# Edge sums on one core: the one-hot matrices of a turn in three pieces, the first of them, with the local numbers, made one turn ahead

## The chip, the core and the metric

The kernel runs on 1 core of one Trainium2 chip. The metric is the device time of one execution in microseconds (us). A core has five engines with a queue of instructions each: TensorE (PE in the rows, PEld for its weight loads), VectorE (DVE), ScalarE (ACT), GpSimd (POOL) and SyncE (SP). Each runs its queue in order, and they wait for each other by semaphores only.

## What is computed

The reference is a chain of four layers on x (128 x 128 x 128, so 16384 nodes with 128 features): a dense graph attention, a sparse one over 524288 edges that picks experts, a graph convolution and a mixture of experts. The change lies in the sparse attention, in these lines:

```python
a_src = (h * att_src).sum(-1)
a_dst = (h * att_dst).sum(-1)
e = leaky_relu(a_src[src] + a_dst[dst], negative_slope=0.2)
ee = exp(e - e_max[dst])
denom = segment_sum(ee, dst, num_segments=M)
...
agg = segment_sum(h[src] * alpha[:, :, None], dst, num_segments=M)
```

h has 16 numbers a node (4 heads of 4), e one number a head. The kernel sums the weights (4) and the weighted rows (16) of all edges of a node together, 20 numbers (`ROW`), and divides afterwards.

## The kernel before: how the edge sums are made

`sums_stage` (L1053) takes the edges after they have been sorted by target. They lie in 768 tiles (`TQ * P`) of 128 units with 8 edges each (`RUN`); every tile belongs to one block of 128 target nodes. A turn takes T = 4 tiles, so there are 192 turns, written as a loop over three turns, since `got`, `hot`, `parts`, `ps_d` and `ps_s` have three buffers each. `msg`, `local` and `turned` have one, and `ps_t` two (of a tile each). A turn's parts run on different engines, and each engine is at a part of another turn:

- GpSimd (`turn`, L1119) gathers the rows of the edges of a turn with four indirect DMAs (L1127), one a tile, into `got`. For turn n + 3 it first waits for `msg_ready` of turn n, as both use the same buffer of `got`.
- VectorE: `localise` (L1241) turns the target of each of the 4096 edges into its number within its block (L1244, 32 numbers a partition, into `local`). It waits for the four gathers (`gathered`) and, by `at_least(dve, s_done, it - 2)`, until the sums of the turn three before are done, since those read the buffer of `hot` that is written next. `one_hot` (L1234) compares these numbers with a row of places (L1237), which gives `hot`, the one-hot matrices of the turn: 32 of 128 x 128, in halves of 16. `messages` (L1248) makes the exponents of a turn (L1251 to L1259) from `ps_d`. `turn` (L1267) multiplies the gathered rows with the weights (L1271), then splits the fp32 products into three bf16 parts together with ScalarE: L1279 takes the high part off, L1284 gives the low one. `add` (L1261) brings the sums of the turn before from `ps_s` into X (L1263).
- TensorE: `turn_hot` (L1135) transposes the 32 one-hot matrices of turn it + 2, tile by tile (L1142, 8 a tile), into the two buffers of `ps_t`, waiting for `hot_ready` (one half of `hot` covers two tiles) and for `t_used`, ScalarE's copy of the tile two before. Then `sums` (L1155) of turn it multiplies `hot` with the parts (L1161, 32 matmuls), and `scores` (L1146) of turn it + 2 reads the transposed matrices (L1151).
- ScalarE (`turn`, L1201): copies the high part (L1207) and the middle part (L1209) of the split, then the four transposed tiles of turn it + 2 out of `ps_t` (L1194), then the exponential of turn it + 1 (L1199, `w_ready`), then the list of sources of a later turn (L1187).

VectorE's order within turn it is: L1271 (waits for `w_ready`), `localise` of turn it + 2, first half of `one_hot`, L1279 (waits for L1207), second half, L1284 (waits for L1209), `messages` of turn it + 1, `add` of turn it - 1. The words for one buffer that is read and written again stand in these lines:

```python
dve.wait_ge(gathered[u], 16 * T * (k + 1))
at_least(dve, s_done, it - 2)
```

Of the kernel before, what the change touches and what calls it, by code (L numbers as in the profile page):

```python
# [19 lines left out]
P = 128  # L20
# [19 lines left out]
RUN = 8  # L40
# [38 lines left out]
def at_least(engine, semaphore, value):  # L79

    if not isinstance(value, int) or value > 0:
        engine.wait_ge(semaphore, value)
# [970 lines left out]
def sums_stage(nc, K, D):  # L1053
# [4 lines left out]
    N = T * RUN  # L1058
# [6 lines left out]
    with ExitStack() as ctx:  # L1065
# [10 lines left out]
        local, adst, both = sb("local", [P, N], BF16), sb("adst", [P, N, HEADS]), sb("both", [P, 2, N, HEADS])  # L1076
# [16 lines left out]
        alive = lambda it: not isinstance(it, int) or 0 <= it <= last  # L1093
# [12 lines left out]
        def turns(body, engine):  # L1106

            for it in range(3):
                body(it, it, 0)
            with engine.Fori(0, TURNS // 3 - 2) as i:  # L1110
                for u in range(3):
                    body(3 * i + 3 + u, u, i + 1)
            for u in range(3):
                body(TURNS - 3 + u, u, TURNS // 3 - 1)

        @block.sync
        def _(sp):
            sp.dma_start(steps[:, :], D["unit_steps"].rearrange("(p t) c -> p (t c)", p=P)).then_inc(loaded, 16)
# [14 lines left out]
        @block.tensor  # L1133
        def _(pe):
            def turn_hot(it, u):  # L1135
                for t in range(T):
                    n = T * it + t
                    if t % 2 == 0:
                        pe.wait_ge(hot_ready, 2 * it + t // 2 + 1)
                    at_least(pe, t_used, n - 1)  # L1140
                    for r in range(RUN):
                        ins = pe.transpose(ps_t[t % 2][:, r, :], hot[u][:, :, t * RUN + r], K.ident_b[:, :])  # L1142
                    ins.then_inc(t_done, 1)

            def scores(it, u):
                dst = blocks_of(nc, mybir.EngineType.PE, K.dst_blocks, it * T, T)  # L1146
                at_least(pe, d_used, it - 2)
                for t in range(T):
                    pe.wait_ge(t_used, T * it + t + 1)
                    for r in range(RUN):  # L1150
                        ins = pe.matmul(d_view(u)[:, t * RUN + r, :], turned[:, t * RUN + r, :],  # L1151
                                        K.dst_parts[:, bass.ds(dst[t], 1), :].rearrange("p a c -> p (a c)"), start=True,
                                        stop=True)
                ins.then_inc(d_done, 1)

            def sums(it, u):
                pe.wait_ge(parts_ready, it + 1)
                at_least(pe, s_used, it - 2)
                for t in range(T):
                    for r in range(RUN):  # L1160
                        ins = pe.matmul(ps_s[u][:, t, 0:3 * ROW], hot[u][:, :, t * RUN + r],  # L1161
                                        parts[u][:, t * RUN + r, :], start=r == 0, stop=r == RUN - 1)
                ins.then_inc(s_done, 1)

            def turn(it, u, k):
                if alive(it + 2):
                    turn_hot(it + 2, (u + 2) % 3)
                sums(it, u)
                if alive(it + 2):
                    scores(it + 2, (u + 2) % 3)  # L1170

            pe.wait_ge(row_ready, 1)
            pe.matmul(ps_s[2][:, 0, 0:1], under[:, :], base[:, :], start=True, stop=True).then_inc(base_done, 1)
            pe.wait_ge(list_ready, 1)
            for q in range(TQ):
                ins = pe.transpose(ps_d[q // 4][:, q % 4 * P:(q % 4 + 1) * P], unit[:, q * P:(q + 1) * P], K.ident)
            ins.then_inc(idx_done, 1)
            pe.wait_ge(idx_ready, 1)
            for it in range(2):
                turn_hot(it, it)  # L1180
                scores(it, it)
            turns(turn, pe)
# [48 lines left out]

        @block.vector
        def _(dve):
            def one_hot(it, u, half):  # L1234

                part = slice(half * N // 2, (half + 1) * N // 2)
                dve.tensor_tensor(hot[u][:, :, part], places[:, :, part],  # L1237
                                  local[:, part].unsqueeze(1).to_broadcast([P, P, N // 2]),
                                  ALU.is_equal).then_inc(hot_ready, 1)

            def localise(it, u, k):  # L1241
                dve.wait_ge(gathered[u], 16 * T * (k + 1))
                at_least(dve, s_done, it - 2)
                dve.tensor_tensor(local[:, :].rearrange("e (t k) -> e t k", t=T), got[u][:, :, :, ROW],  # L1244
                                  K.dst_bases[:, bass.ds(it * T, T)].unsqueeze(2).to_broadcast([P, T, RUN]), ALU.subtract)
                dve.drain()

            def messages(it, u):  # L1248
                rows = got[u][:, :, :, :].rearrange("e t k c -> e (t k) c")
                dve.wait_ge(d_done, it + 1)  # L1250
                dve.tensor_reduce(adst[:, :, :], d_view(u).rearrange("e n (s h) -> e n h s", s=3), AX.X, ALU.add)  # L1251
                dve.drain().then_inc(d_used, 1)
                dve.tensor_tensor(bound, adst[:, :, :], K.top[:, :].unsqueeze(1).to_broadcast([P, N, HEADS]), ALU.add)
                dve.tensor_tensor(sc, adst[:, :, :], rows[:, :, 0:HEADS], ALU.add)
                dve.drain()
                dve.scalar_tensor_tensor(out=both[:, :, :, :], in0=both[:, :, :, :], scalar=0.2, in1=both[:, :, :, :],
                                         op0=ALU.mult, op1=ALU.max)
                dve.drain()
                dve.tensor_tensor(sc, sc, bound, ALU.subtract).then_inc(diff_ready, 1)  # L1259

            def add(it, u):  # L1261
                dve.wait_ge(s_done, it + 1)
                dve.tensor_reduce(tile_sums[:, :, bass.ds(T * it, T)].rearrange("p c t -> p t c"),  # L1263
                                  ps_s[u][:, 0:T, 0:3 * ROW].rearrange("p t (s c) -> p t c s", s=3), AX.X,
                                  ALU.add).then_inc(s_used, 1)

            def turn(it, u, k):  # L1267
                ahead, v = it + 2, (u + 2) % 3
                rows = got[u][:, :, :, :].rearrange("e t k c -> e (t k) c")
                dve.wait_ge(w_ready, it + 1)  # L1270
                dve.tensor_tensor(msg[:, :, HEADS:ROW].rearrange("e n (h c) -> e n h c", c=GE),  # L1271
                                  rows[:, :, HEADS:ROW].rearrange("e n (h c) -> e n h c", c=GE),
                                  msg[:, :, 0:HEADS].unsqueeze(3).to_broadcast([P, N, HEADS, GE]), ALU.mult)
                dve.drain().then_inc(msg_ready, 1)
                if alive(ahead):
                    localise(ahead, v, k if u == 0 else k + 1)
                    one_hot(ahead, v, 0)
                dve.wait_ge(high_ready, it + 1)
                dve.tensor_tensor(msg[:, :, :], msg[:, :, :], parts[u][:, :, 0:ROW], ALU.subtract)  # L1279
                dve.drain().then_inc(rest_ready, 1)  # L1280
                if alive(ahead):
                    one_hot(ahead, v, 1)
                dve.wait_ge(mid_ready, it + 1)
                dve.tensor_tensor(parts[u][:, :, 2 * ROW:3 * ROW], msg[:, :, :], parts[u][:, :, ROW:2 * ROW], ALU.subtract)  # L1284
                dve.drain().then_inc(parts_ready, 1)  # L1285
                if alive(it + 1):
                    messages(it + 1, (u + 1) % 3)
                if alive(it - 1):
                    add(it - 1, (u + 2) % 3)

            dve.tensor_copy(places[:, :, :], K.iota.unsqueeze(2).to_broadcast([P, P, N]))
            dve.memset(one[:, :], 1.0)
# [14 lines left out]
            dve.drain().then_inc(list_ready, 1)  # L1307
            for it in range(2):
                localise(it, it, 0)
                one_hot(it, it, 0)  # L1310
                one_hot(it, it, 1)
                dve.drain()
            messages(0, 0)
            turns(turn, dve)
            add(last, 2)

# [1422 lines left out]
```

## Time and profile before

| | us |
|---|---|
| median of 3 runs | 6356.43 (6347.15 to 6368.24) |
| the profiled execution, its own time | 6364.19 |
| its span | 6362.3 |
| busy in the span: PE / PEld / DVE | 3051.1 / 2683.1 / 4460.7 |
| busy in the span: ACT / POOL | 2119.1 / 1904.3 |
| L1237, all one-hot halves of this stage (384) | 470.4 |
| L1127, all gathers of this stage (768) | 968.0 |

The profiled execution lies 7.8 us above the median of the runs. The stage of the edge sums takes the stretch from about 2680 to 4343 us after the span's start, a quarter of it. The shares of busy time are averages over many stages, so what the change is worth is to be read from this stretch alone: from the timeline of a turn, where each row has a start, a duration and, in brackets, how long the engine was idle before it and what ended that.

### The profile page before, as it was taken

To read this page: it belongs to the slowest core of one execution; us is meant where nothing else is said; L and a number is where in the kernel's file an instruction comes from. 1 tells how busy PE (TensorE), PEld (TensorE's weight loads), DVE (VectorE), ACT (ScalarE), POOL (GpSimd) and SP (SyncE) were. 2 spreads that over 40 slices of the span, in tenths; PEclk is the share of its full clock that TensorE was granted. 3 is DMA by queue.
4 is the path that set the end of the run, shared out by engine and by line. 5 is a ranking of instruction groups with operands and counts; after the bars stand their busy time and mean duration, and the time that the engine had idled before them with its cause. 6 is when DMAs were issued, how large, how long until landed. Compare 5 with 4: busy or idle time off the path is not lost. (4 is left out here: it accounts for less than half of the span.)

```text
span 6362.3 us, 100891 instructions
## 1 busy us (share of the span) xinstructions
PE 3051.1 (48%) x32420; PEld 2683.1 (42%) x32421; DVE 4460.7 (70%) x8502; ACT 2119.1 (33%) x3586; POOL 1904.3 (30%) x1654
## 2 busy tenths in 40 slices
PE   4633000111003333377777777771899784339700
PEld 3522000110003333376676777761666574238600
DVE  7677899889546777688888888877444455753366
ACT  4744000110000000166666666662444342114300
POOL 3022000000347200165555555550000003750176
PEclk8855555555555555566666565665999896569855
DMA  3000000000128889611111111122000001138722
GB/s 113 0 28 28 26 0 0 0 0 0 36 56 283 299 303 307 223 41 40 40 40 40 40 41 40 40 39 66 15 0 0 11 1 46 51 115 264 213 76 73
DMA packets 330643, 482.77 MB, mean 76 GB/s; under 512 B 51327, under 2 KB 254389, under 8 KB 309444
## 3 DMA queue, kind: packets, MB, share of 16 engines
q1 hardware_dynamic: 144724, 297.07, 14.0%
q0 software_dynamic: 62192, 110.85, 7.0%
q10 hardware_dynamic: 123648, 73.94, 3.8%
q8 instruction: 31, 0.51, 0.0%
q14 instruction: 48, 0.39, 0.0%
HBM read 362.86 MB, written 115.55 MB: 75 GB/s over the span
## 5 line engine op out<-in xcount | busy, mean ns | idle before, releaser
L1127 POOL DMA_INDIRECT su_got<-unit_rows,su_src x768 | 968.0, 1260 | 1233.7 <-ACTq L1188 557.6
L1142 PE MATMUL su_ps_t<-ident_b,su_hot 128*128 128x128 bf16 x6144 | 700.6, 298 | 427.2 <-DVE su_hot L1237 299.8
L1142 PEld LDWEIGHTS su_ps_t<-ident_b,su_hot 128*128 128x128 bf16 x6144 | 597.2, 161 | 504.0 <-issue 311.0
L1194 ACT ACTIVATE su_turned<-su_ps_t 128x1024 bf16<-128x1024 bf16 x768 | 740.8, 1016 | 59.1 <-PE su_ps_t L1142 59.1
L1004 PE MATMUL ro_ps<-parts,ro_hot 128*128 x5120 | 289.8, 234 | 448.3 <-DVE ro_hot L1031 448.3
L653 PE MATMUL so_ps<-const,so_keys 128*128 128x128 f32 x448 | 78.9, 359 | 883.1 <-DVEq L616 774.5
L1237 DVE TENSOR_TENSOR su_hot<-su_places,su_local 128x2048 bf16<-128x2048 bf16 x384 | 470.4, 1225 | 36.7
L1004 PEld LDWEIGHTS ro_ps<-parts,ro_hot 128*128 128x128 bf16 x5120 | 265.0, 127 | 473.4 <-issue 472.3
L653 PEld LDWEIGHTS so_ps<-const,so_keys 128*128 128x128 f32 x448 | 75.3, 193 | 886.6 <-DVEq L616 776.0
L744 POOL DMA_INDIRECT fi_probe<-sorted_keys,fi_chunk_idx x129 | 123.2, 955 | 1074.4 <-DVEq L829 1033.6
L1161 PE MATMUL su_ps_s<-su_parts,su_hot 128*128 128x60 bf16 x6144 | 416.5, 242 | 7.4 <-DVEq L1285 7.4
L1161 PEld LDWEIGHTS su_ps_s<-su_parts,su_hot 128*128 128x128 bf16 x6144 | 411.8, 167 | 7.6 <-DVEq L1285 7.6
L1037 DVE TENSOR_REDUCE ro_rows<-ro_ps 128x640 f32<-128x1920 f32 x160 | 344.5, 2154 | 96.8 <-DMA unit_rows<-ro_rows 96.7
L2546 POOL DMA_INDIRECT cl_got<-expert_results,place x256 | 254.9, 996 | 416.0 <-PEq L2502 338.3
L1756 DVE SCALAR_TENSOR_TENSOR X<-x_ps_o,x_g,X 128x128 f32 (+1 forms) x512 | 144.2, 345 | 318.7 <-PE x_ps_o L1602 314.1
L663 ACT ACTIVATE so_keys<-so_ps 128x512 f32<-128x512 f32 x112 | 62.1, 601 | 902.5 <-PE so_ps L653 902.2
L585 DVE TENSOR_TENSOR so_keys<-so_keys 128x2048 f32<-128x2048 f32 (+1 forms) x152 | 288.6, 1899 | 60.3 <-ACT so_keys L663 50.8
L1602 PEld LDWEIGHTS x_ps_o<-x_W,x_hid 128*128 128x128 f32 x2048 | 256.9, 199 | 121.2 <-ACT x_hid L1677 75.8
L1602 PE MATMUL x_ps_o<-x_W,x_hid 128*128 128x128 f32 x2048 | 264.4, 285 | 49.7 <-ACT x_hid L1677 49.7
L586 DVE TENSOR_TENSOR so_keys<-so_keys 128x2048 f32<-128x2048 f32 (+1 forms) x152 | 287.6, 1892 | 0.0
L2145 POOL DMA_INDIRECT expert_rows<-R,place x256 | 254.1, 992 | 103.2 <-issue 78.3
L1031 DVE TENSOR_SCALAR ro_hot<-ro_lows,const 128x4096 bf16<-128x4096 bf16 x160 | 206.4, 1290 | 110.1 <-DMA ro_lows<-src_low 109.7
(431 smaller groups left out, 7294.0 us busy)
## 6 DMA issues: line engine op xcount, KB each, us to landing
ro_lows<-src_low SPq DMA_DIRECT2D x160, 1024.0 KB
unit_rows<-ro_rows ACTq DMA_DIRECT2D x160, 336.0 KB
ce_w<-in_fpack SPq DMA_DIRECT2D x144, 321.0 KB, 4.1
ce_x<-expert_rows SPq DMA_DIRECT2D x144, 128.0 KB, 3.5
expert_results<-ce_out ACTq DMA_DIRECT2D x144, 128.0 KB, 3.7
su_got<-unit_rows,su_src POOLq DMA_INDIRECT x768
rows_between<-X SPq DMA_DIRECT2D x32, 256.0 KB, 2.0
out_x<-cl_z SPq DMA_DIRECT2D x32, 256.0 KB, 2.2
```

The costliest lines, as they stand in the source:

```text
L585: dve.tensor_tensor(o[:, :, 0, :], a[:, :, 0, :], a[:, :, 1, :], ALU.min)
L586: dve.tensor_tensor(o[:, :, 1, :], a[:, :, 0, :], a[:, :, 1, :], ALU.max)
L1004: ins = pe.matmul(ps[u][:, t * RUN + n, 0:3 * ROW], hot[u][:, t * RUN + n, :], K.parts[:, bass.ds(src[t], 1), :].rearrange("p a c -> p (a ...
L1037: dve.tensor_reduce(rows[u][:, :, :, 0:ROW].rearrange("e t k c -> e (t k) c"), ps[u][:, :, 0:3 * ROW].rearrange("e n (s c) -> e n c s", s= ...
L1127: pool.indirect_dma_start(got[u][:, t, :, :].rearrange("e k c -> e (k c)"), None, D["rows"], bass.IndirectOffsetOnAxis(ap=src[u][:, t:t + ...
L1142: ins = pe.transpose(ps_t[t % 2][:, r, :], hot[u][:, :, t * RUN + r], K.ident_b[:, :])
L1161: ins = pe.matmul(ps_s[u][:, t, 0:3 * ROW], hot[u][:, :, t * RUN + r], parts[u][:, t * RUN + r, :], start=r == 0, stop=r == RUN - 1)
L1194: act.activation(turned[:, t * RUN:(t + 1) * RUN, :], ps_t[t % 2][:, :, :], ACT.Copy).then_inc(t_used, 1)
L1237: dve.tensor_tensor(hot[u][:, :, part], places[:, :, part], local[:, part].unsqueeze(1).to_broadcast([P, P, N // 2]), ALU.is_equal).then_i ...
L1602: ins = pe.matmul(ps_o[e % 2][:, u, :], hid[e % 2][:, c, u * P:(u + 1) * P], W2[:, e % E, c, :], start=c == 0, stop=c == C2 - 1)
L2145: pool.indirect_dma_start(D["slots"], bass.IndirectOffsetOnAxis(ap=K.place[:, b, c:c + 1], axis=0), K.R[:, b, :], None).then_inc(sent, 16)
L2546: pool.indirect_dma_start(got[it % R][:, u, c, :], None, D["results"], bass.IndirectOffsetOnAxis(ap=K.place[:, U * it + u, c:c + 1], axis= ...
```

## The change

The one-hot matrices of a turn are made in three pieces instead of two: piece 0 holds tile 0 (8 matrices), piece 1 tiles 1 and 2 (16), piece 2 tile 3 (8). Turn it makes pieces 1 and 2 of turn it + 2 where the two halves were made, but without `localise` ahead of them. At its end, behind `messages` and `add`, it makes `localise` and piece 0 of turn it + 3. Piece 0 and the local numbers of turn 2 are made ahead of the loop. TensorE waits for `hot_ready` ahead of tiles 0, 1 and 3.

```diff
@@ turn_hot, TensorE
-                    if t % 2 == 0:
-                        pe.wait_ge(hot_ready, 2 * it + t // 2 + 1)
+                    if t != 2:
+                        pe.wait_ge(hot_ready, 3 * it + (t + 1) // 2 + 1)
@@ VectorE
-            def one_hot(it, u, half):
-
-                part = slice(half * N // 2, (half + 1) * N // 2)
+            def one_hot(it, u, n):
+
+                part = slice((0, 1, 3)[n] * RUN, (1, 3, 4)[n] * RUN)
                 dve.tensor_tensor(hot[u][:, :, part], places[:, :, part],
-                                  local[:, part].unsqueeze(1).to_broadcast([P, P, N // 2]),
+                                  local[:, part].unsqueeze(1).to_broadcast([P, P, part.stop - part.start]),
                                   ALU.is_equal).then_inc(hot_ready, 1)
@@ turn, VectorE
                 dve.drain().then_inc(msg_ready, 1)
                 if alive(ahead):
-                    localise(ahead, v, k if u == 0 else k + 1)
-                    one_hot(ahead, v, 0)
+                    one_hot(ahead, v, 1)
                 dve.wait_ge(high_ready, it + 1)
...
                 dve.drain().then_inc(rest_ready, 1)
                 if alive(ahead):
-                    one_hot(ahead, v, 1)
+                    one_hot(ahead, v, 2)
                 dve.wait_ge(mid_ready, it + 1)
...
                 if alive(it - 1):
                     add(it - 1, (u + 2) % 3)
+                if alive(it + 3):
+                    localise(it + 3, u, k + 1)
+                    one_hot(it + 3, u, 0)
@@ ahead of the loop, VectorE
             for it in range(2):
                 localise(it, it, 0)
-                one_hot(it, it, 0)
-                one_hot(it, it, 1)
+                for n in range(3):
+                    one_hot(it, it, n)
                 dve.drain()
             messages(0, 0)
+            localise(2, 2, 0)
+            one_hot(2, 2, 0)
             turns(turn, dve)
```

How this orders VectorE's queue, in the second turn of the stage (it = 1; the others repeat it). Before, one turn, with the semaphores that an instruction waits for:

```order
L1271 TENSOR_TENSOR su_msg<-su_got,su_msg 128x32x16 [waits su_w_ready]
L1244 TENSOR_TENSOR su_local<-su_got,dst_bases 128x32 [waits su_s_done,su_gathered0]
L1237 TENSOR_TENSOR su_hot<-su_places,su_local 128x128x16
L1279 TENSOR_TENSOR su_msg<-su_msg,su_parts 128x640 [waits su_high_ready]
L1237 TENSOR_TENSOR su_hot<-su_places,su_local 128x128x16
L1284 TENSOR_TENSOR su_parts<-su_msg,su_parts 128x32x20 [waits su_mid_ready]
L1251 TENSOR_REDUCE su_adst<-su_ps_d 128x128 [waits su_d_done]
L1253 TENSOR_TENSOR su_both<-su_adst,top 128x128
L1254 TENSOR_TENSOR su_both<-su_adst,su_got 128x128
L1256 SCALAR_TENSOR_TENSOR su_both<-su_both 128x256
L1259 TENSOR_TENSOR su_both<-su_both 128x128
L1263 TENSOR_REDUCE X<-su_ps_s 128x4x20 [waits su_s_done]
```

The change, the same turn from the row behind L1271 on:

```order
L1237 TENSOR_TENSOR su_hot<-su_places,su_local 128x128x16
L1278 TENSOR_TENSOR su_msg<-su_msg,su_parts 128x640 [waits su_high_ready]
L1237 TENSOR_TENSOR su_hot<-su_places,su_local 128x128x8
L1283 TENSOR_TENSOR su_parts<-su_msg,su_parts 128x32x20 [waits su_mid_ready]
L1251 TENSOR_REDUCE su_adst<-su_ps_d 128x128 [waits su_d_done]
L1253 TENSOR_TENSOR su_both<-su_adst,top 128x128
L1254 TENSOR_TENSOR su_both<-su_adst,su_got 128x128
L1256 SCALAR_TENSOR_TENSOR su_both<-su_both 128x256
L1259 TENSOR_TENSOR su_both<-su_both 128x128
L1263 TENSOR_REDUCE X<-su_ps_s 128x4x20 [waits su_s_done]
L1244 TENSOR_TENSOR su_local<-su_got,dst_bases 128x32 [waits su_s_done,su_gathered1]
L1237 TENSOR_TENSOR su_hot<-su_places,su_local 128x128x8
```

L1244 has gone from behind L1271 to the end of the turn, with its two waits, and it is now that of turn it + 3: the gathers and the freed buffer that it waits for are those of a turn later. (L1279 and L1284 have become L1278 and L1283.)

TensorE's queue in `turn_hot`, at the transposes of one turn, with what the change takes out and puts in:

```order
-L1142 MATMUL su_ps_t<-ident_b,su_hot 128x128 x16
+L1142 MATMUL su_ps_t<-ident_b,su_hot 128x128 x8
 L1139 REGISTER_ALU
-L82 REGISTER_ALU
-L1142 MATMUL su_ps_t<-ident_b,su_hot 128x128 x8
+L1142 MATMUL su_ps_t<-ident_b,su_hot 128x128 x8
+L82 REGISTER_ALU
+L1142 MATMUL su_ps_t<-ident_b,su_hot 128x128 x8
+L1139 REGISTER_ALU
```

L1139 sets up a wait for a piece of `hot`. It stood ahead of the third tile and stands now ahead of the second and of the fourth; the order of the matmuls is the same.

## Rows read from the trace of the kernel before

**Rows 1.** Stretches: the stage as a whole (columns in the first line)

```profile
core 0: us, PE busy (x) PEld busy (x) DVE busy (x) ACT busy (x) POOL busy (x), PEclk, DMA share, GB/s
2680.00:4343.00 1663.00, 1235.27 (x18432) 1158.21 (x18432) 1331.34 (x2304) 1064.00 (x1534) 963.93 (x764) 0.62 0.17 40
```

**Rows 2.** Waits of VectorE, 3002.57 to 4004.20: us in total, times, longest us

```profile
DVE su_msg L1271 <- ACT su_msg L1199: 56.0, 117, 0.5
DVE su_local L1244 <- DMA su_got<-unit_rows,su_src: 44.5, 61, 0.9
DVE su_local L1244 <- PE su_ps_s L1161: 20.3, 54, 0.4
```

**Rows 3.** Timeline, a turn, to its exponential: start us, us, what [idle before]

```profile
3002.57 0.69 DVE L1271 TENSOR_TENSOR su_msg<-su_got,su_msg 128x512 f32<-128x512 f32 x1 [0.47 <-ACT su_msg L1199]
...
3004.00 0.22 DVE L1244 TENSOR_TENSOR su_local<-su_got,dst_bases 128x32 bf16<-128x32 f32 x1 [0.73 <-DMA su_got<-unit_rows,su_src]
3004.10 0.94 POOL L1127 DMA_INDIRECT su_got<-unit_rows,su_src  x1 [1.87 <-DVEq L1274]
3004.30 1.23 DVE L1237 TENSOR_TENSOR su_hot<-su_places,su_local 128x2048 bf16<-128x2048 bf16 x1
3005.35 0.99 POOL L1127 DMA_INDIRECT su_got<-unit_rows,su_src  x1 [0.30 <-issue]
3005.44 0.82 DVE L1279 TENSOR_TENSOR su_msg<-su_msg,su_parts 128x640 f32<-128x640 f32 x1
...
3005.66 1.22 PE L1142 MATMUL su_ps_t<-ident_b,su_hot 128*128 128x128 bf16 x16 [1.98 <-DVE su_hot L1237]
3006.32 0.74 ACT L1209 ACTIVATE su_parts<-su_msg 128x640 bf16<-128x640 f32 x1 [2.18 <-DVEq L1280]
3006.37 1.22 DVE L1237 TENSOR_TENSOR su_hot<-su_places,su_local 128x2048 bf16<-128x2048 bf16 x1
3006.64 1.77 POOL L1127 DMA_INDIRECT su_got<-unit_rows,su_src  x1 [0.30 <-issue]
3006.97 1.91 ACT L1194 ACTIVATE su_turned<-su_ps_t 128x1024 bf16<-128x1024 bf16 x2
3007.52 0.82 DVE L1284 TENSOR_TENSOR su_parts<-su_msg,su_parts 128x640 bf16<-128x640 f32 x1
...
3008.03 1.99 PE L1142 MATMUL su_ps_t<-ident_b,su_hot 128*128 128x128 bf16 x16 [1.14 <-ACT su_turned L1194]
...
3009.14 1.94 ACT L1194 ACTIVATE su_turned<-su_ps_t 128x1024 bf16<-128x1024 bf16 x2 [0.26 <-PE su_ps_t L1142]
...
3009.81 2.14 PE L1161 MATMUL su_ps_s<-su_parts,su_hot 128*128 128x60 bf16 x32
...
3010.42 0.40 DVE L1263 TENSOR_REDUCE X<-su_ps_s 128x240 f32 x1
3010.97 0.30 ACT L1199 ACTIVATE su_msg<-su_both 128x128 f32<-128x128 f32 x1
```

**Rows 4.** Timeline, the next turn, to the localise of the one after

```profile
3011.31 0.69 DVE L1271 TENSOR_TENSOR su_msg<-su_got,su_msg 128x512 f32<-128x512 f32 x1 [0.49 <-ACT su_msg L1199]
...
3012.39 0.22 DVE L1244 TENSOR_TENSOR su_local<-su_got,dst_bases 128x32 bf16<-128x32 f32 x1 [0.39 <-PE su_ps_s L1161]
3012.68 1.23 DVE L1237 TENSOR_TENSOR su_hot<-su_places,su_local 128x2048 bf16<-128x2048 bf16 x1
3012.84 1.89 POOL L1127 DMA_INDIRECT su_got<-unit_rows,su_src  x1 [3.17 <-DVEq L1274]
...
3014.70 0.74 ACT L1209 ACTIVATE su_parts<-su_msg 128x640 bf16<-128x640 f32 x1 [1.83 <-DVEq L1280]
...
3018.20 2.20 PE L1161 MATMUL su_ps_s<-su_parts,su_hot 128*128 128x60 bf16 x32
...
3018.36 0.97 POOL L1127 DMA_INDIRECT su_got<-unit_rows,su_src  x1 [0.30 <-issue]
...
3021.09 0.22 DVE L1244 TENSOR_TENSOR su_local<-su_got,dst_bases 128x32 bf16<-128x32 f32 x1 [0.71 <-DMA su_got<-unit_rows,su_src]
```

## The prediction

> **What bounds the kernel now.** The change touches one stage, so the first view is the stretch of the edge sums as a whole. In 1663.0 us VectorE is busy for 1331.34, TensorE for 1235.27, ScalarE for 1064.00, GpSimd for 963.93 [rows 1]: nobody is full, so the turn is set by waits. The second view, VectorE's waits over 117 turns (1001.63 us, so 8.56 us a turn), names three: 56.0 us ahead of L1271 for ScalarE's exponential, 44.5 ahead of L1244 for the gathers, 20.3 ahead of L1244 for TensorE's sums [rows 2]. The first is the gap that the change means to fill: 56.0 / 117 = 0.48 us a turn, 0.48 x 189 turns = 90 us. The third view, the timeline of two turns, is to show how long a turn's other links are. I count from the start of L1271 (clock 0 of a turn).
>
> The present loop, in the longer turn [rows 3]: L1271 at 0 (3002.57), L1244 at 1.43 (it waited for the gathers), first half at 1.73, L1279 at 2.87, ScalarE's L1209 at 3.75, its four copies until 8.51, the exponential at 8.40 by its row, the next L1271 at 8.74. VectorE was done with L1263 at 8.25. So the chain is VectorE up to L1279, then ScalarE; it ends 0.49 us after VectorE. Beside it run two chains that nobody waits for much, and they are what matters. **Sums:** from the start of L1209 TensorE still needs transposes and sums; L1161 ends 3011.95 - 3006.32 = 5.63 and 3020.40 - 3014.70 = 5.70 us later [rows 3, 4], 5.67 on average: about 9.4 in the clock of its own turn, that is after the next L1271 has begun. **Gathers:** the first starts 0.84 us after L1271 ends (3003.26 to 3004.10, 3012.00 to 3012.84); those of the second turn are through at 3019.33 and L1244 goes at 3021.09, 1.76 us later, which is 9.78 in that turn's clock [rows 4].
>
> Before, L1244 of turn it stands behind L1271 of turn it and waits for the sums of turn it - 1 and for gathers that began in turn it - 1: both have some 9 to 10 us. The change puts L1244 ahead of the next L1271 and for one turn further on: at the end of turn it, it waits for the sums of that same turn it and for gathers that were allowed by the L1271 of that same turn. What had over 9 us now has to fit within the turn itself.
>
> **The change part by part.** *Length of a piece.* 512 fp32 elements take 0.69 us and 640 take 0.82 [rows 3], so 0.17 is fixed. A half takes 1.23 [rows 3], a piece of 8 matrices then 0.17 + 1.06 / 2 = 0.70; between bounds of 0.62 (half) and 0.82. An instruction begins 0.09 before the end of such a comparison (3004.30 + 1.23 against 3005.44), so it holds the queue for 0.61. Three pieces cost 0.17 us a turn more than two halves. The Trainium skill, VectorE: DVE Perf Modes, section The TRN2 errata, speaks against smaller pieces in the same way: each instruction out of SBUF pays a fixed 58 cycles at 0.96 GHz. Worked out from that page, an estimate, the piece would be (58 + 512) / 0.96 = 0.59 us, and the sum below 0.11 us a turn, 21 us, lower; the fixed 0.17 of the rows is kept.
>
> *Start of the turn.* L1244 and its drain leave the place behind L1271. Piece 1 starts 0.11 after L1271 (as the second half does after L1279: 3006.26 to 3006.37), at 0.80; L1279, which starts 1.14 after a 16-matrix comparison, at 1.94; the copy it waits for (L1207, started just after L1271) is over by then. L1209 starts 0.88 after L1279 (3005.44 to 3006.32), at 2.82, instead of 3.75 in the longer turn and 3.39 in the next [rows 3, 4]. That gain, 0.57 to 0.93 us, is real, and the two chains that matter profit from it.
>
> *Middle.* Piece 2 runs from 2.87 to 3.57, where the half took 1.23. L1284 is then held by L1209 (ends 3.56) and starts at about 3.66, and L1263 ends 3.30 later (3007.52 to 3010.82), at 6.96. ScalarE's exponential comes 4.65 after L1209, ends at 7.77 and is no longer waited for.
>
> *End of the turn, sums.* L1161 ends 5.67 after L1209: at 8.49. Piece 0 a turn ahead does not shorten this, because TensorE's third and fourth tiles wait for ScalarE's copies of the first and second, and these wait behind L1209. From there to the start of L1244 the trace has a row of 0.44 (3011.95 to 3012.39 [rows 3, 4]), in which VectorE's own register work and drain may be what was slow, so it is an upper bound; TensorE to ScalarE, the nearest hand-over, has 0.12 (eight of the sixteen transposes done at 3009.02, copy at 3009.14), the lower. A gain is excluded. I take 0.30, between them and nearer to VectorE's own row. L1244 starts at 8.79.
>
> *End of the turn, gathers.* Four gathers wait for L1271: start at 0.69 + 0.84 = 1.53. A gather that begins while a comparison runs ends 0.82 after it (3012.84, over at 3014.73, comparison over at 3013.91; likewise 3006.64), otherwise it takes 0.94 to 0.97. Here the first begins under piece 1 (over at 2.03) and ends at 2.85; the second, 0.30 later at 3.15, begins under piece 2 and ends at 4.39; the others at 5.64 and 6.89. With 1.76 to L1244: 8.65.
>
> *What is queued behind it.* L1244 is in VectorE's queue, so piece 0 and the next L1271 stand behind it, and with L1271 the copies of ScalarE and the next gathers. L1244 to the comparison is 0.30 (3004.00 to 3004.30), the piece 0.61: the next L1271 starts at 8.79 + 0.91 = 9.70. So the 0.48 us of idle time is filled with 0.91 us of work that waits 1.8 us for its own inputs (6.96 to 8.79).
>
> *The sum.* A turn goes from 8.56 to 9.70 us: +1.14. 189 turns do the `localise` of a later one: +215 us, and about 1 us for the three pieces ahead of the loop. Against the profiled execution's own time 6364.2 + 216 = 6580; that execution lies 7.8 us above the median of the runs, so the forecast of the median is **6572 us** (+3.4%).
>
> Bounds of the same case: hand-over 0.12 gives 9.52 (-34 us), 0.44 gives 9.84 (+26 us); the piece at 0.62 or 0.82, -15 or +23 us. The granted clock is 0.62 of full in this stretch [rows 1], and sixteen transposes took 1.22 us after 1.98 us of idle time, 1.99 in the next group [rows 3]. With TensorE idle longer, the later group could also go at 1.22; the sums would then end some 0.3 us earlier, and the gathers decide.
>
> **The rivals.** *(a) The gathers end last.* If TensorE is quicker than counted, L1244 goes by the gathers: 8.65 + 0.91 = 9.56 a turn, 1.00 x 189 = 189 us, 6546. For it: only 0.14 us lies between the two. Against: TensorE's waits in the old place were about as frequent as those for the gathers. Even if no gather ever met a comparison, they would end at 1.53 + 4 x 0.95 + 3 x 0.30 = 6.23, and the turn would be 6.23 + 1.76 + 0.91 = 8.90, still +0.34, or 64 us, so 6421.
>
> *(b) Both late.* The gathers meet a third comparison (0.6 more), or the two waits, each with its own scatter, take the later of two each time: 10.0 to 10.1 a turn, 1.5 x 189 = 284 us, 6640.
>
> *(c) The other side: the gap is filled and nothing is waited for.* If L1244 found sums and gathers ready, it would go 0.3 after L1263, at 7.26, and the next L1271 at 8.17: -0.39 x 189 = -74 us, 6283. For it: the idle time ahead of L1271 is there in every turn [rows 2], and ScalarE's chain would allow 7.8 + 0.3. The point from which it decides: sums and gathers over by 7.3 in their own turn, and it is faster than now only below 7.65. Against: the sums would have to end 0.8 and the gathers 1.0 us sooner than the links in the rows add up to, the gathers alone with no collision make 7.99.
>
> *(d) No difference.* That needs a turn of 8.5 to 8.65, so L1244 at 7.6 to 7.75: a faster TensorE, gathers without collisions and a landing 0.3 us quicker than the row, all together. That the change does something else than it says can be left aside: the order of the instructions has L1244, with both its waits, at the end of the turn.
>
> **How the numbers follow.** Forecast (sums last) 0.60, (a) 0.24, (b) 0.11, (c) 0.03, (d) 0.02. The range goes from 6510 (below (a) by the smaller bounds of piece and transposes, about 9.37 a turn) to 6635 (hand-over 0.44, longer piece and scatter, 10.03 a turn); it leaves out (c), (d), the case without collisions and the outer part of (b). A measurement of this kernel tells about 0.3% from no change, 19 us. All of the first three cases are slower by more: slower 0.95, within 0.3% 0.02, faster 0.03.
>
> **What would show it.** In the changed kernel's trace: the turn at 9.5 to 9.9 us; no idle time ahead of L1271; L1244 idle for 1.5 to 2 us a turn, over 300 us in all, ended by L1161 and, in part of the turns, by the gathers; L1209 starting 2.8 us after L1271; from L1209's start to the end of L1161 still about 5.7 us; pieces of 0.70 us; four gathers with two of them over 1.1 us. The prediction is wrong if L1244 goes right behind L1263, or if the time from L1209 to the end of L1161 has become much shorter. Its step on the sums is wrong if nearly all of the wait is ended by the gathers.

## The result and the profile after

The changed kernel takes 6618.05 us (median of 4 runs, 6609.76 to 6630.06) against 6359.91 for the kernel before: ratio 1.0409, 95% interval 1.0383 to 1.0435. The forecast was 6572 us, range 6510 to 6635. The profiled execution took 6630.06 us.

How long the stage has become stands in the instances of L1271, 192 in both kernels (count, shortest/median/longest in ns, first and last start). Before and after, with what VectorE waited for ahead of it:

```profile
L1271 DVE TENSOR_TENSOR su_msg<-su_got,su_msg x192: 691/693/694, 2694.9 to 4336.6; 128x512 f32<-128x512 f32 x192
its engine sat idle before it (us, times) until:
  ACT su_msg L1199: 95.0, 191
```

```profile
L1271 DVE TENSOR_TENSOR su_msg<-su_got,su_msg x192: 682/684/693, 2703.5 to 4609.1; 128x512 f32<-128x512 f32 x192
its engine sat idle before it (us, times) until:
  ACT su_msg L1199: 2.1, 2
```

From the first to the last it is 1641.7 us before and 1905.6 after: +264 us, which is the difference of the profiled executions (6630.1 - 6364.2 = 266). The gap of 95 us has gone, as the change says. What came instead is in VectorE's waits, 2700 to 4500 (us in total, times, longest), to be held against [rows 2]:

```profile
DVE su_local L1244 <- DMA su_got<-unit_rows,su_src: 375.7, 181, 5.3
DVE su_adst L1251 <- issue: 11.4, 60, 0.2
DVE su_local L1244 <- PE su_ps_s L1161: 1.9, 1, 1.9
DVE su_msg L1271 <- ACT su_msg L1199: 1.1, 1, 1.1
```

L1244 waits in each of the 181 turns, some 2 us each. A turn in the timeline of the changed kernel, which answers to [rows 3, 4]:

```profile
3008.89 0.68 DVE L1271 TENSOR_TENSOR su_msg<-su_got,su_msg 128x512 f32<-128x512 f32 x1
...
3009.70 1.22 DVE L1237 TENSOR_TENSOR su_hot<-su_places,su_local 128x2048 bf16<-128x2048 bf16 x1
...
3010.42 1.32 POOL L1127 DMA_INDIRECT su_got<-unit_rows,su_src  x1 [4.17 <-DVEq L1274]
3010.84 0.82 DVE L1278 TENSOR_TENSOR su_msg<-su_msg,su_parts 128x640 f32<-128x640 f32 x1
...
3011.72 0.74 ACT L1209 ACTIVATE su_parts<-su_msg 128x640 bf16<-128x640 f32 x1 [1.26 <-DVEq L1279]
3011.78 0.69 DVE L1237 TENSOR_TENSOR su_hot<-su_places,su_local 128x1024 bf16<-128x1024 bf16 x1
3012.04 1.24 POOL L1127 DMA_INDIRECT su_got<-unit_rows,su_src  x1 [0.30 <-issue]
...
3014.69 0.43 DVE L1256 SCALAR_TENSOR_TENSOR su_both<-su_both 128x256 f32<-128x256 f32 x1
3014.84 1.09 POOL L1127 DMA_INDIRECT su_got<-unit_rows,su_src  x1 [0.30 <-issue]
...
3015.21 2.18 PE L1161 MATMUL su_ps_s<-su_parts,su_hot 128*128 128x60 bf16 x32
3015.41 0.40 DVE L1263 TENSOR_REDUCE X<-su_ps_s 128x240 f32 x1
...
3017.78 0.22 DVE L1244 TENSOR_TENSOR su_local<-su_got,dst_bases 128x32 bf16<-128x32 f32 x1 [1.97 <-DMA su_got<-unit_rows,su_src]
3018.07 0.69 DVE L1237 TENSOR_TENSOR su_hot<-su_places,su_local 128x1024 bf16<-128x1024 bf16 x1
3018.68 0.69 DVE L1271 TENSOR_TENSOR su_msg<-su_got,su_msg 128x512 f32<-128x512 f32 x1
```

In the clock of the turn (0 at 3008.89): L1209 at 2.83, L1161 over at 8.50, the fourth gather through at 7.04, L1244 at 8.89, the next L1271 at 9.79. VectorE had nothing to do from 6.92 on. L1161 was over 0.39 us before L1244; so it was the gathers, by a little. This turn is on the long side: as medians of turns 21 to 160, read from all starts, the gathers are through at 7.04, L1244 starts at 8.83, that is 1.77 us after them, L1161 is over at 8.49 and the turn takes 9.74.

Two things in the trace are not in this turn. Read from all starts of L1244, six turns took 11.0 us, 27 turns apart, and the last 20 took 11.79 us on average (8.99 before). In the long turns one gather goes late on GpSimd, here the one at 2953.93. The kernel before has it too, as often (2.16 us of idle time instead of 0.30, first at 2912.95, then every 27 turns), and there it costs a turn 0.4 us at most:

```profile
2950.82 1.32 POOL L1127 DMA_INDIRECT su_got<-unit_rows,su_src  x1 [4.25 <-DVEq L1274]
...
2953.93 0.94 POOL L1127 DMA_INDIRECT su_got<-unit_rows,su_src  x1 [1.79 <-issue]
```

A turn near the end of the loop has the same gathers, with the same durations, but they land later (fourth through at 4518.61, L1244 3.71 us after it instead of 1.85):

```profile
4511.57 0.68 DVE L1271 TENSOR_TENSOR su_msg<-su_got,su_msg 128x512 f32<-128x512 f32 x1
...
4517.52 1.09 POOL L1127 DMA_INDIRECT su_got<-unit_rows,su_src  x1 [0.30 <-issue]
...
4522.32 0.22 DVE L1244 TENSOR_TENSOR su_local<-su_got,dst_bases 128x32 bf16<-128x32 f32 x1 [3.84 <-DMA su_got<-unit_rows,su_src]
```

The bill, at L1244 from its first to its last start (1641.6 us before, 1904.2 after, +262.6): the last 20 turns, (11.79 - 8.99) x 20 = +56; the six long ones, 6 x (11.0 - 8.55) = +15; the other 165 have a mean of (1904.2 - 235.8 - 66.0) / 165 = 9.71, against (1641.6 - 179.8) / 171 = 8.55 before, +191. Together 262.

### The profile page after: what moved, and what is told of

The parts are those of the page before. It is cut to its first block and busy times, and to the rows that moved or that the text cites. A ratio compares the mean times of both kernels' runs of the same rounds, so it can differ in the third digit from the quotient of the medians.

```text
span 6628.2 us, 101522 instructions
## 1 busy us (share of the span) xinstructions
PE 3099.6 (47%) x32420; PEld 2690.4 (41%) x32421; DVE 4490.4 (68%) x8694; ACT 2119.0 (32%) x3586; POOL 1821.5 (27%) x1654
## 5 line engine op out<-in xcount | busy, mean ns | idle before, releaser
L1127 POOL DMA_INDIRECT su_got<-unit_rows,su_src x768 | 885.7, 1153 | 1588.5 <-DVEq L1274 834.8
L1142 PE MATMUL su_ps_t<-ident_b,su_hot 128*128 128x128 bf16 x6144 | 755.6, 302 | 635.5 <-DVE su_hot L1237 367.8
L1237 DVE TENSOR_TENSOR su_hot<-su_places,su_local 128x1024 bf16<-128x1024 bf16 (+1 forms) x576 | 500.6, 870 | 59.2
L1161 PE MATMUL su_ps_s<-su_parts,su_hot 128*128 128x60 bf16 x6144 | 417.9, 245 | 6.9 <-DVEq L1284 6.9
L1161 PEld LDWEIGHTS su_ps_s<-su_parts,su_hot 128*128 128x128 bf16 x6144 | 413.8, 167 | 7.1 <-DVEq L1284 7.1
L1244 DVE TENSOR_TENSOR su_local<-su_got,dst_bases 128x32 bf16<-128x32 f32 x192 | 42.1, 219 | 423.7 <-DMA su_got<-unit_rows,su_src 421.8
L1207 ACT ACTIVATE su_parts<-su_msg 128x640 bf16<-128x640 f32 x192 | 141.6, 738 | 561.3 <-DVEq L1274 561.3
```

Source lines behind the costliest of these rows:

```text
L1127: pool.indirect_dma_start(got[u][:, t, :, :].rearrange("e k c -> e (k c)"), None, D["rows"], bass.IndirectOffsetOnAxis(ap=src[u][:, t:t + ...
L1237: dve.tensor_tensor(hot[u][:, :, part], places[:, :, part], local[:, part].unsqueeze(1).to_broadcast([P, P, part.stop - part.start]), ALU. ...
```

## The experiments

Theory S says that the sums of the same turn hold L1244 at least as much as the gathers do; theory G that the gathers alone decide. For both, the wait at the end of the turn is the whole loss, and the rival to both is that the pieces are. "Turn" is the median distance between two starts of `localise`'s subtraction, "stage" the distance from its first to its last start (before: 8.66 and 1641.6; the median of a row of turns that alternate between 8.4 and 8.7). Ratios are to the kernel before, run on the same chip.

### A loop of six turns, as a control

Some of the experiments need six buffers, and so a loop of six turns. This one has the loop and not the buffers.

```diff
-            for it in range(3):
+            for it in range(6):
                 body(it, it, 0)
-            with engine.Fori(0, TURNS // 3 - 2) as i:
-                for u in range(3):
-                    body(3 * i + 3 + u, u, i + 1)
+            with engine.Fori(0, TURNS // 6 - 2) as i:
+                for u in range(6):
+                    body(6 * i + 6 + u, u, i + 1)
```

> Control: the changed kernel with the loop of the edge sums unrolled over six turns instead of three, buffers as they are. Both theories: same time as the changed kernel, 6618 within 0.3%, turn of 9.74 us.

Measured: 6596.97 us, ratio 1.0379 (1.0360 to 1.0399). Turn 9.74, stage 1897.6. The interval overlaps that of the changed kernel; the longer loop gives 7 us of the stage at most. In the profiled executions another 16 us lie behind the stage: from the last L1244 to the end it is 2018.1 us, against 2034.4 in the changed kernel, though the work there is the same. The other changed kernels with a longer loop have the 2018 to 2020 us too, the kernels in the old order 2037 to 2040, whatever their loop. Why is open, so what a change in the stage is worth is read below from the stage, or against this control.

### Six buffers of gathered rows: only the sums are left

```diff
-        ... three("got", [P, T, RUN, UROW])
+        ... [sb(f"got{k}", [P, T, RUN, UROW]) for k in range(6)]
-                at_least(pool, msg_ready, it - 2)
+                at_least(pool, msg_ready, it - 5)
```

with six source lists, written four turns ahead.

> The changed kernel with six buffers of gathered rows and of source lists instead of three, so that the gathers of turn n + 3 need not wait for L1271 of turn n; the sums' wait stays. Theory S (the sums of the same turn hold L1244 as much as the gathers do, 0.3 to 0.4 us after L1161's end): the normal turn stays at 9.65 to 9.75, only the long turns (11.0 each 27th, 11.7 to 13 in the last 20) go, about -55 us: 6563. Theory G (gathers alone decide, the sums would let L1244 go 0.12 after L1161): turn 9.5, 6520.

Measured: 6528.10 us, ratio 1.0273 (1.0254 to 1.0293); turn 9.60, stage 1830.1. The wait ahead of `localise` (L1250 here, the sums are L1164) has the other name in all turns but has hardly become shorter:

```profile
DVE su_local L1250 <- PE su_ps_s L1164: 330.2, 187, 1.9
```

The timeline gives the hand-over that the prediction had to bound: the sums are over at 3013.75 and `localise` starts 0.22 us later.

```profile
3005.26 0.68 DVE L1277 TENSOR_TENSOR su_msg<-su_got,su_msg 128x512 f32<-128x512 f32 x1
...
3005.67 1.08 POOL L1130 DMA_INDIRECT su_got<-unit_rows,su_src  x1 [0.30 <-issue]
...
3011.57 2.18 PE L1164 MATMUL su_ps_s<-su_parts,su_hot 128*128 128x60 bf16 x32
...
3013.97 0.22 DVE L1250 TENSOR_TENSOR su_local<-su_got,dst_bases 128x32 bf16<-128x32 f32 x1 [1.81 <-PE su_ps_s L1164]
```

The sums alone hold a turn at 9.60, 0.14 below the control: neither theory's number, S expected 9.65 to 9.75 and G 9.5. The six long turns and the slow last 20 (9.60 now) have gone, so both came in by way of the gathers. Taking the gathers away gives back 67 us of the control's stage; 1830.1 - 1641.6 = 188 us stay.

### Six buffers of one-hot matrices: only the gathers are left

```diff
-        ... three("hot", [P, P, N], BF16)
+        ... [sb(f"hot{k}", [P, P, N], BF16) for k in range(6)]
                 dve.wait_ge(gathered[u], 16 * T * (k + 1))
-                at_least(dve, s_done, it - 2)
+                at_least(dve, s_done, it - 5)
```

> The changed kernel with six buffers of one-hot matrices instead of three, so that L1244 need not wait for the sums of its own turn; the gathers' wait stays. Theory S alone (sums last): turn falls to 9.56 (the rows' landing of 1.76), -35 us. Theory G (gathers last, landing 1.85 after the fourth gather): turn stays at 9.74, no change beyond 0.3%, long turns stay.

Measured: 6597.33 us, ratio 1.0377 (1.0358 to 1.0397), turn 9.73, stage 1894.9: the same as the control, and the wait has one name left:

```profile
DVE su_local L1247 <- DMA su_got<-unit_rows,su_src: 375.6, 182, 4.6
```

Theory S alone is out: the sums are second, 0.14 us behind. Removing the second of two parallel waits gives nothing, removing the first gives only the distance between them.

### Both: neither wait is left

Six buffers of each were the first choice (run a_both6, expected at 6287 us), but it gave no kernel to time: `keep` needs 3072 bytes a partition, and 960 were left. So this one has six buffers of rows and four of one-hot matrices, in a loop of twelve turns.

```diff
-                at_least(pool, msg_ready, it - 2)
+                at_least(pool, msg_ready, it - 5)
...
-                at_least(dve, s_done, it - 2)
+                at_least(dve, s_done, it - 3)
```

> The changed kernel with six buffers of gathered rows and source lists and four of one-hot matrices (loop over twelve turns), so that neither wait is left at the end of a turn. Theory (the two waits together are the whole loss, and the filled gap is real): L1244 goes right behind L1263, turn 8.15 to 8.25 us, no long turns: 6600 - 191 x 1.7 = 6275, about 1.3% below the kernel before. Rival R (the loss lies in the third piece or in VectorE's longer work, or ScalarE's chain takes over): turn above 8.5 us, no faster than before.

Measured: 6219.70 us, ratio 0.9789 (0.9773 to 0.9805), turn 7.82. The whole loss, and more, hung on the two waits; a cost of the pieces does not show. 7.82 is below the 8.15 to 8.25 expected. But the stage is 1521.0, a mean of 7.96: one turn in twelve takes 9.8 to 10.5.

The same in a loop of six, with six buffers of each. They fit because `keep`, used only behind the loop, now shares its memory with buffers that are done by then:

```diff
+        keep = eb("keep", [P, TQ * P])
         early.close()
...
-        keep = sb("keep", [P, TQ * P])
```

> The changed kernel with six buffers of gathered rows, source lists and one-hot matrices and a loop of six turns; `keep`, used only after the loop, shares its memory with buffers that are done by then. In a_both12 one turn in twelve took 2.2 us more than the others. Theory (that is the end of the long loop body): turn 7.82 throughout, 14 x 2.2 = 30 us less than a_both12: 6190, 2.6% below the kernel before. Rival (those turns are late for another reason, such as the gathers): 6220 as a_both12.

Measured: 6188.42 us, ratio 0.9734 (0.9721 to 0.9747); turn 7.82, stage 1491.0, as expected. A turn of VectorE in it has no wait at all (L1277 is the old L1271, L1250 `localise`, L1269 `add`; no brackets, so no idle time):

```profile
3003.45 0.69 DVE L1277 TENSOR_TENSOR su_msg<-su_got,su_msg 128x512 f32<-128x512 f32 x1
3004.26 1.23 DVE L1243 TENSOR_TENSOR su_hot<-su_places,su_local 128x2048 bf16<-128x2048 bf16 x1
3005.41 0.82 DVE L1284 TENSOR_TENSOR su_msg<-su_msg,su_parts 128x640 f32<-128x640 f32 x1
3006.34 0.69 DVE L1243 TENSOR_TENSOR su_hot<-su_places,su_local 128x1024 bf16<-128x1024 bf16 x1
3007.06 0.83 DVE L1289 TENSOR_TENSOR su_parts<-su_msg,su_parts 128x640 bf16<-128x640 f32 x1
...
3009.97 0.40 DVE L1269 TENSOR_REDUCE X<-su_ps_s 128x240 f32 x1
3010.29 0.21 DVE L1250 TENSOR_TENSOR su_local<-su_got,dst_bases 128x32 bf16<-128x32 f32 x1
3010.57 0.69 DVE L1243 TENSOR_TENSOR su_hot<-su_places,su_local 128x1024 bf16<-128x1024 bf16 x1
3011.27 0.69 DVE L1277 TENSOR_TENSOR su_msg<-su_got,su_msg 128x512 f32<-128x512 f32 x1
```

### The same buffers in the old order

Without this the gain could be the buffers' alone. The kernel before, with halves and `localise` in its old place, and the buffers and the loop of a_six:

```diff
-                at_least(pool, msg_ready, it - 2)
+                at_least(pool, msg_ready, it - 5)
...
-                at_least(dve, s_done, it - 2)
+                at_least(dve, s_done, it - 5)
```

> The kernel before with the same buffers and loop as a_six. Theory (these buffers are worth only the gathers' wait in the old order, and the earlier piece 0.49 us a turn on top): turn 8.31, 6300, as b_got6; a_six 94 to 110 us below it. Rival: the buffers bring most of a_six's gain, 6220 or less.

Measured: 6308.03 us, ratio 0.9923 (0.9909 to 0.9937), turn 8.31, stage 1590.4. The waits show the gap still there:

```profile
DVE su_msg L1277 <- ACT su_msg L1202: 85.5, 184, 0.5
DVE su_local L1250 <- PE su_ps_s L1164: 51.9, 154, 0.4
```

So the buffers bring 50 us and the changed kernel, on top of them, 120 (6308.0 to 6188.4), where 94 to 110 were expected. Of the 120, 99 lie in the stage (1590.4 to 1491.0, 0.49 us a turn): that is what the change is worth once nothing is waited for. Most of the rest lies behind the stage (2040.2 to 2019.6 us) and is the open difference named at the control. Two steps on the way:

> The kernel before (halves, localise in its old place) with the buffers of a_both12: six of gathered rows and source lists, four of one-hot matrices, loop over twelve turns. Theory (the added buffers alone take VectorE's waits at L1244 away, the earlier piece is worth the rest): no wait at L1244, turn 8.3 us, the shortest seen in the kernel before: about 6305, so a_both12 is quicker by 80 us through the change itself. Rival R (the buffers bring all of it): turn 7.8 to 7.9, 6220.

Measured: 6329.08 us, ratio 0.9970 (0.9957 to 0.9983), turn 8.31, stage 1614.9. The turn is as expected; the total is 24 us above the expectation, and here, too, one turn in twelve takes 9.6 to 10.5. The interval of the ratio excludes rival R.

> The kernel before with six buffers of gathered rows and source lists alone. The gathers' wait at L1244 goes (0.38 us a turn on average), the sums' stays with 0.1 us beyond the register work: turn 8.35 to 8.4, about 6325, between before and b_both12. If the gathers' wait only gives way to that for the sums: no change, 6355.

Measured: 6303.72 us, ratio 0.9928 (0.9904 to 0.9952), turn 8.31, stage 1589.4, 21 us better than expected. It is as good as b_six: in the old order more buffers of `hot` bring nothing. The wait that is put down to the sums in b_six, of 0.3 to 0.4 us in 154 turns, cannot be for them: with six buffers they are those of six turns before. It is VectorE's own work ahead of the subtraction.

### Which part of the change costs

`localise` alone, one turn ahead at the end of the turn, the halves as before:

```diff
                 if alive(ahead):
-                    localise(ahead, v, k if u == 0 else k + 1)
                     one_hot(ahead, v, 0)
...
                 if alive(it - 1):
                     add(it - 1, (u + 2) % 3)
+                if alive(it + 3):
+                    localise(it + 3, u, k + 1)
```

> The kernel before with halves, and only localise moved to the end of the turn and one turn further. Theory (the earlier waits are the loss): the second half (1.23 us) now lies over the second gather, L1244 at 9.3 us of the turn, next L1271 0.3 later, turn 9.6 us, about +195 us and some 45 us for the last turns: 6590 to 6605. Rival R (pieces are the loss): turn 8.6 or less, 6330 to 6365.

Measured: 6588.33 us, ratio 1.0368 (1.0351 to 1.0385), turn 9.59; 2 us below the expected 6590 to 6605. The move of `localise` alone brings nearly the whole loss. In the timeline L1271 starts at 3004.31 and the next L1244 at 3013.62, 9.31 later: the sum of the links, gathers under the halves included, is right to 0.01 us.

The pieces alone, in the old place (8, 8 and 16 matrices):

```diff
-                part = slice(half * N // 2, (half + 1) * N // 2)
+                part = slice((0, 1, 2)[n] * RUN, (1, 2, 4)[n] * RUN)
...
                     one_hot(ahead, v, 0)
+                    one_hot(ahead, v, 1)
```

> The kernel before with three pieces in the old place: tile 0 and tile 1 behind each other where the first half was, localise unmoved. Theory (a piece costs 0.61 in VectorE's queue, two of them 1.22 against 1.14): +0.08 us a turn, +15 us, 6375. Rival R (more instructions and more hot_ready waits are the loss): +1 us a turn, 6550 or more.

Measured: 6336.44 us, ratio 0.9968 (0.9956 to 0.9981), stage 1623.7 against 1641.6: a little faster, where both theories expected slower. The gathers point to the reason. Three of them in a turn of b_split take 1.27, 1.03 and 1.04 us, the fourth 0.95:

```profile
3006.51 1.29 DVE L1237 TENSOR_TENSOR su_hot<-su_places,su_local 128x1024 bf16<-128x1024 bf16 x2
3006.75 1.27 POOL L1127 DMA_INDIRECT su_got<-unit_rows,su_src  x1 [3.17 <-DVEq L1274]
...
3007.72 0.82 DVE L1280 TENSOR_TENSOR su_msg<-su_msg,su_parts 128x640 f32<-128x640 f32 x1
3008.32 1.03 POOL L1127 DMA_INDIRECT su_got<-unit_rows,su_src  x1 [0.30 <-issue]
...
3008.66 1.22 DVE L1237 TENSOR_TENSOR su_hot<-su_places,su_local 128x2048 bf16<-128x2048 bf16 x1
...
3009.66 1.04 POOL L1127 DMA_INDIRECT su_got<-unit_rows,su_src  x1 [0.30 <-issue]
```

against up to 1.89 and 1.77 in [rows 3, 4]. The first gather is held by the first short piece only and gets in at the boundary between the two. So the next two come at another time: the second meets the last 0.22 us of the fp32 subtraction L1280 (7.72 to 8.54, gather over 0.81 after it), the third the last 0.22 us of the long comparison. VectorE's wait for the gathers, 2700 to 4300, falls from 80.6 us over 105 turns to 24.5 us over 25 turns. That explanation was read from the rows, not tried by itself.

### Why the last 20 turns are slow

Every turn of the changed kernel gathers the rows of the first turn's tiles; the sums are then those of other edges.

```diff
-                act.activation(src[u][:, :], K.unit_idx[:, bass.ds(it * T, T)], ACT.Copy)
+                act.activation(src[u][:, :], K.unit_idx[:, 0:T], ACT.Copy)
```

> The changed kernel in which every turn gathers the rows of the first turn's four tiles (the sums are then of other edges). Theory T (the last 20 turns are slow because of which rows they gather, the padding of the unit list): all turns 9.7 to 9.8 us but each 27th, 6570. Rival (their place in the run makes them slow): last 20 turns still 11.6 us or more, 6600 to 6620.

Measured: 6585.66 us in the one run (6570 expected), turn 9.76, last 20 turns 9.80, stage 1866.0 against 1904.2. It is which rows they gather; the six long turns stay. In the stretch 4480 to 4560 of the changed kernel the DMA engines are busy for 0.36 of the time for 30 GB/s (the last two columns), in an ordinary one for 0.14 at 35 GB/s. The third line is a_src0 near its end, where it stays at 0.14:

```profile
3003.00:3100.00 97.00, 67.03 (x960) 60.93 (x960) 70.66 (x130) 55.01 (x81) 45.99 (x41) 0.59 0.14 35
4480.00:4560.00 80.00, 47.24 (x664) 42.80 (x664) 47.96 (x89) 37.93 (x55) 30.87 (x28) 0.56 0.36 30
4480.00:4540.00 60.00, 39.84 (x579) 36.37 (x580) 42.72 (x79) 33.21 (x48) 27.52 (x24) 0.61 0.14 34
```

That the slow rows are the padding at the end of the unit list, which is clamped to one last row, fits, but was not tried by itself.

## Why the prediction came out as it did, point by point

- **The gap is filled.** Right. L1271's 95.0 us of waiting have become 2.1.
- **Start and middle of the turn.** Right: piece 1 at 0.81 (0.80 forecast), L1209 at 2.83 (2.82), piece 2 of 0.69 us (0.70 forecast from the rows; the other estimate, 0.59, was too low), L1263 over at 6.92 (6.96).
- **End of the turn, sums.** L1161 over at 8.50 (8.49), so the links add up. The hand-over was taken as 0.30 and is 0.22 (a_got6), so the sums would let L1244 go at 8.71, not 8.79.
- **End of the turn, gathers.** This is the step that failed. Taken: 8.65, second behind the sums at 8.79. Measured: 8.83 as the median (8.89 in the turn shown), and last. The term that was too small is the fourth gather: it takes 1.09 us and not 0.95, because it begins under L1256 (3014.69 to 3015.12) and ends 0.81 after it, so the gathers are through at 7.04 and not at 6.89. The prediction let only comparisons hold a gather back. The landing was sized right: 1.77 as the median (1.85 in the turn shown), 1.76 taken. So the gathers let L1244 go at 8.81 and the sums at 8.71. Rival (a), with a chance of 0.24, is what happened, as a_hot6 shows, and at a price above the one worked out for it: the turn is 9.74 to 9.79, where (a) had 9.56 and the forecast 9.70.
- **Why (a) was held unlikely.** The prediction argued that the sums ended about as many waits at L1244 as the gathers (54 and 61, [rows 2]). b_six has such waits in 154 turns with no sums left to wait for, so those rows were VectorE's own work and were no evidence for the sums.
- **Luck in the size.** The forecast's turn is near because the hand-over was taken 0.08 us too long and the gathers' end 0.15 us too early: 8.79 was worked out for a chain that was not last, and lies 0.04 from where the other one ended.
- **What is queued behind it.** Right: 0.90 us from L1244 to the next L1271 (0.91).
- **The sum.** +216 us forecast, +258 measured (6618.05 - 6359.91). What is missing: the last 20 turns, (2.80 - 1.14) x 20 = 33 us; the six long turns, 6 x (2.45 - 1.14) = 8 us; 0.02 us in each other turn, 3 us. All 189 turns were costed by the same two, taken from the middle of the stage. The kernel before did show slower turns at its end (8.99 on average), and the prediction has no row of it; in it the gathers had until behind the next L1271 to land, 9.78 in their turn's clock [rows 4], and the slowness was mostly hidden. That was a cover, taken away by the change, whose price was never read.
- **Rival (c)**, the change with nothing to wait for, did not come, and was priced too high: 8.17 a turn, where a_six has 7.82. The 0.30 us ahead of L1244, taken from where it stood behind L1271, was counted after the end of L1263 as 0.30; in a_six L1250 starts 0.32 after the start of L1269, so this work goes on beside `add`.
- **Signs to look for.** The turn in 9.5 to 9.9, L1244 idle for over 300 us, L1209 at 2.8, two gathers over 1.1: all there. "In part of the turns by the gathers" became all of them but one, and by the prediction's own sign its step on the sums is wrong for that: they ended when forecast, but they were not last.

## What to carry to other kernels

An idle gap says what an instruction put there costs only if its inputs are there by then: moving an instruction earlier brings its waits with it, and everything behind it in the queue pays for them. Work out, for each semaphore it waits for, when in the turn it comes, before asking how long the gap is. Two waits that end almost together must be removed together: here, each alone gave nothing or little, both turned +3.8% into -2.7%.

And look at the last turns of a loop, not only at the middle, before multiplying by the number of turns.

## What the runs showed of the hardware

- A gather of GpSimd that begins more than 0.06 us into a VectorE instruction with two inputs in SBUF, and more than 0.2 us before its end, ends 0.81 to 0.84 us after it, in all such instances in the traces of these kernels (some that begin earlier do as well); other gathers take 0.94 to 0.99 in nearly all instances. So it is under the bf16 comparisons (3009.70 + 1.22 = 3010.92, gather over at 3011.74) and under L1256, an fp32 scalar_tensor_tensor: the 189 gathers that met it in the changed kernel took 1.08 to 1.18 us. The fp32 tensor_tensor instructions hold one back too: in a_got6 the gather of 3005.67 began under L1277 (3005.26 to 3005.94) and took 1.08, and in the kernel before the one of 3202.83 began under L1279, which ran until 3203.61, and took 1.60. In the turn shown L1278 held nothing, as it began at 3010.84, when the gather of 3010.42 had long been there. L1251, a tensor_reduce out of PSUM, held none of 189 (0.94 to 0.96).

```profile
3202.79 0.82 DVE L1279 TENSOR_TENSOR su_msg<-su_msg,su_parts 128x640 f32<-128x640 f32 x1
3202.83 1.60 POOL L1127 DMA_INDIRECT su_got<-unit_rows,su_src  x1 [0.30 <-issue]
```

- The Trainium skill, SBUF — State Buffer, section SBUF: two separate sides, says that VectorE and GpSimd share a port pair by an exclusive lock, and names VectorE operations with two SBUF inputs, against GpSimd operations that read SBUF. By that rule, the trace agrees: all that held a gather, which reads its list of sources from SBUF, have two. The page also gives the pair for the whole instruction to whichever starts first. That is not what the rows show for a gather: the comparison of 3004.30 began 0.30 us after L1244 while the gather of 3004.10 to 3005.04 was under way, and the one of 3012.68 0.29 us after it with none under way [rows 3, 4]; so a gather that came first held it back by nothing, and the measurement decides.
- One gather starts 1.5 us late on GpSimd (1.79 us of idle time ahead of it instead of 0.30) every 27 turns, 264 us apart, in the changed kernel and in a_src0, and every 27 turns, 231 us apart, in the kernel before (2.16 us); in a_got6 it is every 24 turns, 231 us apart, and there nobody waits for it. With the same buffers it thus goes by the number of gathers and not by the time. The profile names no releaser. The cause stays open.
- In a loop body of twelve turns one turn in twelve takes some 2.2 us more, in one of six nothing stands out: 6219.70 against 6188.42 us, and 6329.08 against 6308.03. The kernels of each pair also differ in the buffers of one-hot matrices, four and six; a loop of twelve with nothing else changed was not run.
